# Down products of a routed tile: features split 128 and 48, five products in place of six

### Which function is being tuned?

```python
h = _layernorm(x, axis=-1) * (1 + cb) + sb          # 2048 tokens x 256
g = jnp.einsum('th,nfh->ntf', h, gate_w)            # 8 experts, F = 176
u = jnp.einsum('th,nfh->ntf', h, up_w)
e = jnp.einsum('ntf,nhf->nth', jax.nn.silu(g) * u, down_w)
routed = jnp.einsum('nth,tn->th', e, wmat)          # wmat: two weights a token
x = x + gb * (routed + shared)
```

### What was edited?

The down weights' 176 rows and the activation's 176 features are split in 128 and 48 rather than 88 and 88. The 48 rows of the weights are staged twice, in partitions 16 to 63 and 80 to 127, with zeros in 0 to 15 and 64 to 79; the second transpose takes the last 64 features into partitions 0 to 63. ScalarE writes their high part, and VectorE writes their low part into partitions 64 to 127 of the same tile. So one product of 128 rows covers low by high and high by high of the 48, and one of 80 rows covers high by low. The low part takes two VectorE operations, and the staging of the down weights three transfers, after zero fills by GpSimd.

```diff
+    HALF = P // 2
+    FB = F - P
+    GAP = HALF - FB
...
+            def pool_stage_rows(pool):
+                for r in range(2):
+                    pool.memset(wstage[r][:, W1 + D:], 0.0).then_inc(s_const, 1)
...
-                sp.dma_start(wstage[r][0:FH, W1:].rearrange("p (j n) -> p j n", j=2),
-                             down_t[ds(e, 1)].rearrange("o (j p) n -> p (o j) n", p=FH)).then_inc((s_est0_in, s_est1_in)[r], 16)
+                if e < 2:
+                    sp.wait_ge(s_const, 18 + e)
+                down = down_t[ds(e, 1)].rearrange("o f n -> f (o n)")
+                for to, of in ((wstage[r][:, W1:W1 + D], down[0:P]), (wstage[r][GAP:HALF, W1 + D:], down[P:F]),
+                               (wstage[r][HALF + GAP:P, W1 + D:], down[P:F])):
+                    sp.dma_start(to, of).then_inc((s_est0_in, s_est1_in)[r], 16)
...
-                act.activation(expert(e, 2, 0, W2), wstage[r][0:FH, W1:], ACT.Copy).then_inc(s_ew_hi, 1)
+                act.activation(expert(e, 2, 0, W2), wstage[r][:, W1:], ACT.Copy).then_inc(s_ew_hi, 1)
...
             def pe_tile_act(pe, t, r):
                 pe.wait_ge(s_ea_ready, t + 1)
-                for j in range(2):
-                    last = pe.transpose(ATb[r % 2][0:FH, j * P:(j + 1) * P], av[r % 2][:, j * FH:(j + 1) * FH], ident[:])
+                pe.transpose(ATb[r % 2][:, 0:P], av[r % 2][:, 0:P], ident[:])
+                last = pe.transpose(ATb[r % 2][0:HALF, P:2 * P], av[r % 2][:, F - HALF:F], ident[:])
                 last.then_inc(s_eat_done, 1)
 
             def pe_tile_down(pe, experts, t, r):
                 e = expert_of(pe, experts, r)
                 pe.wait_ge(s_ea_lo, t + 1)
-                for j in range(2):
-                    last = mm3(pe, EDN[r % 2][:, 0:D], parts(avT[r % 2], slice(None), j),
-                               (expert(e, 2, j * D, D), expert(e, 3, j * D, D)), j == 0, j == 1)
-                last.then_inc(s_edn_done, 1)
+                to, (hi, lo) = EDN[r % 2][:, 0:D], avT[r % 2]
+                mm3(pe, to, (hi[:, 0], lo[:, 0]), (expert(e, 2, 0, D), expert(e, 3, 0, D)), True, False)
+                pe.matmul(to, hi[0:HALF + GAP, 1], expert(e, 3, D, D, HALF + GAP), start=False, stop=False)
+                pe.matmul(to, hi[:, 1], expert(e, 2, D, D), start=False, stop=True).then_inc(s_edn_done, 1)
...
             def act_tile_act(act, t, r):
                 act.wait_ge(s_eat_done, t + 1)
-                act.activation(avT[r % 2][0], bank2(ATb[r % 2], P)[0:FH], ACT.Copy).then_inc(s_ea_hi, 1)
+                act.activation(avT[r % 2][0], bank2(ATb[r % 2], P), ACT.Copy).then_inc(s_ea_hi, 1)
...
-                dve.tensor_tensor(avT[q][1], bank2(ATb[q], P)[0:FH], avT[q][0].bitcast(F32), ALU.subtract).then_inc(s_ea_lo, 1)
+                hi, lo = avT[q]
+                dve.tensor_tensor(lo[:, 0], ATb[q][:, 0:P], hi[:, 0].bitcast(F32), ALU.subtract)
+                dve.tensor_tensor(hi[HALF:P, 1], ATb[q][0:HALF, P:2 * P], hi[0:HALF, 1].bitcast(F32), ALU.subtract).then_inc(s_ea_lo, 1)
```

More of the change, by code:

```diff
@@ L41, in adaln_block @@
     ROW = D + META
-    FH = F // 2
+    HALF = P // 2
+    FB = F - P
+    GAP = HALF - FB
     FT = [(f, min(P, FS - f)) for f in range(0, FS, P)]
     UNR = 3
-    assert D == KD * P == 256 and S == TT * P == 256 and NT % UNR == 0 and F <= 256
+    assert D == KD * P == 256 and S == TT * P == 256 and NT % UNR == 0 and 0 < FB <= HALF
     with ExitStack() as ctx:
@@ L1279, in adaln_block @@
             eT = [tuple(h[:, 0, q * S:(q + 1) * S].rearrange("p (k n) -> p k n", k=KD) for h in h2T) for q in range(4)]
-            avT = [tuple(h[0:FH, 1, q * S:(q + 1) * S].rearrange("p (k n) -> p k n", k=2) for h in h2T) for q in range(2)]
+            avT = [tuple(h[:, 1, q * S:(q + 1) * S].rearrange("p (k n) -> p k n", k=2) for h in h2T) for q in range(2)]
             sg = [wstage[q][:, 0:F] for q in range(2)]
@@ L1289, in adaln_block, with expert @@
             pad = exchange[:, 4 * ROW:5 * ROW]
-            def expert(e, part, at, n):
+            def expert(e, part, at, n, rows=P):
                 base = (0, W1, 2 * W1, 2 * W1 + W2)[part]
-                return experts_w[0:(P if part < 2 else FH), ds(e * WE + (base + at), n)]
+                return experts_w[0:rows, ds(e * WE + (base + at), n)]
             def bank2(t, n=256):
@@ L1306, in sp_weights @@
                              gu_t[:, ds(e, 1), :].rearrange("(k p) o n -> p k (o n)", p=P)).then_inc((s_est0_in, s_est1_in)[r], 16)
-                sp.dma_start(wstage[r][0:FH, W1:].rearrange("p (j n) -> p j n", j=2),
-                             down_t[ds(e, 1)].rearrange("o (j p) n -> p (o j) n", p=FH)).then_inc((s_est0_in, s_est1_in)[r], 16)
+                if e < 2:
[4 more added lines that the diff above has]
+                    sp.dma_start(to, of).then_inc((s_est0_in, s_est1_in)[r], 16)
             def act_weights(act, e):
                 r = e % 2
-                act.wait_ge((s_est0_in, s_est1_in)[r], 16 * (e - r) + 32)
+                act.wait_ge((s_est0_in, s_est1_in)[r], 64 * (e // 2 + 1))
                 if e == 0:
@@ L1328, in split_weights @@
                 eng.tensor_tensor(expert(e, 1, 0, W1), wstage[r][:, 0:W1], expert(e, 0, 0, W1).bitcast(F32), ALU.subtract)
-                eng.tensor_tensor(expert(e, 3, 0, W2), wstage[r][0:FH, W1:], expert(e, 2, 0, W2).bitcast(F32),
+                eng.tensor_tensor(expert(e, 3, 0, W2), wstage[r][:, W1:], expert(e, 2, 0, W2).bitcast(F32),
                                   ALU.subtract).then_inc((s_split_even, s_split_odd)[r], 1)
@@ L1459, in dve_tile_lo @@
                 dve.wait_ge(s_ea_hi, t + 1)
-                dve.tensor_tensor(avT[q][1], bank2(ATb[q], P)[0:FH], avT[q][0].bitcast(F32), ALU.subtract).then_inc(s_ea_lo, 1)
+                hi, lo = avT[q]
+                dve.tensor_tensor(lo[:, 0], ATb[q][:, 0:P], hi[:, 0].bitcast(F32), ALU.subtract)
+                dve.tensor_tensor(hi[HALF:P, 1], ATb[q][0:HALF, P:2 * P], hi[0:HALF, 1].bitcast(F32), ALU.subtract).then_inc(s_ea_lo, 1)
             def dve_row_of(dve, t):
-                dve.wait_ge(s_const, 18)
+                dve.wait_ge(s_const, 20)
                 tile_landed(dve, t)
@@ L1656, in _ @@
                     pool_setup(pool)
+                    pool_stage_rows(pool)
                     pool_rstd1(pool, 0, 1)
```

### Where does the old version spend its time?

The page is one execution under the profiler, slowest core; times in us unless marked ns, Lnnn a source line. Parts: engine busy times, 40 slices in busy tenths (PEclk is TensorE's granted clock), DMA queues, the critical chain, the costliest instruction groups (busy, mean ns, idle before and its releaser), DMA issues.

```text
span 286.9 us, 6248 instructions
## 1 busy us (share of the span) xinstructions
PE 261.6 (91%) x1836; PEld 242.4 (84%) x1836; DVE 195.0 (68%) x593; ACT 161.3 (56%) x429; POOL 127.5 (44%) x146
## 2 busy tenths in 40 slices
PE   1799999898999999999999759999999999999980
PEld 1797788897889999888989659989999999999980
DVE  2675875038988672786488746464788857868876
ACT  2437568878467574838336562455656556565530
POOL 3120313754172058858990844600545445444460
PEclk9999999999999999999999968999999999999997
DMA  7894006333331113232170223434753338475745
GB/s 237 277 345 108 0 9 220 95 103 104 103 100 59 37 39 111 75 98 91 45 235 3 75 74 127 155 90 123 201 161 108 121 108 282 151 256 169 208 130 195
DMA packets 29671, 37.50 MB, mean 131 GB/s; under 512 B 4308, under 2 KB 24255, under 8 KB 29640
## 3 DMA queue, kind: packets, MB, share of 16 engines
q1 hardware_dynamic: 25144, 28.24, 33.3%
q0 software_dynamic: 3216, 8.46, 7.9%
q10 hardware_dynamic: 1280, 0.41, 0.6%
HBM read 24.78 MB, written 12.71 MB: 131 GB/s over the span
## 4 chain that ended last, share of the span: by engine, by line
PE 76%; issue 6%; ACT 5%; DMA 4%; DVE 4%; POOL 3%; ACTq 1%; SPq 1%; DVEq 0%; POOLq 0%
PE bank L345 18%; PE bank L347 17%; PE bank L346 16%; PE bank L1140 4%; PE bank L1355 3%; PE bank L1377 3%; PE bank L1112 3%; PE bank L1132 2%; PE bank L1095 2%; PE bank L1123 2%; PE bank L1104 2%; DMA mh<-routed_out 1%; PE bank L1013 1%; DMA routed_out<-yo_all,dest 1%; DMA h2all<-routed_in 1%
## 5 line engine op out<-in xcount | busy, mean ns | idle before, releaser
L1482 POOL DMA_INDIRECT routed_out<-yo_all,dest x35 | 35.2, 1005 | 51.5 <-ACT yo_all L1426 34.7
L345 PE MATMUL bank<-experts_w,h2T_lo 128*128 (+1 forms) x156 | 50.6, 324 | 0.0
L347 PE MATMUL bank<-experts_w,h2T_hi 128*128 (+1 forms) x156 | 47.2, 303 | 0.0
L346 PE MATMUL bank<-experts_w,h2T_hi 128*128 (+1 forms) x156 | 47.0, 301 | 0.0
L708 POOL DMA_INDIRECT routed_in<-h2all,slot_u x32 | 31.7, 991 | 25.7 <-DVE slot_u L689 14.3
L345 PE MATMUL bank<-h2T_hi,wsgu_lo 128*128 128x256 f32 (+1 forms) x96 | 29.1, 303 | 2.9 <-issue 2.9
L346 PEld LDWEIGHTS bank<-experts_w,h2T_hi 128*128 128x128 f32 (+1 forms) x156 | 29.7, 190 | 0.0
L345 PEld LDWEIGHTS bank<-experts_w,h2T_lo 128*128 128x128 f32 (+1 forms) x156 | 29.6, 190 | 0.0
L347 PEld LDWEIGHTS bank<-experts_w,h2T_hi 128*128 128x128 f32 (+1 forms) x156 | 29.3, 188 | 0.0
L347 PE MATMUL bank<-h2T_hi,wsgu_hi 128*128 128x256 f32 (+1 forms) x96 | 28.1, 293 | 0.0
L346 PE MATMUL bank<-h2T_lo,wsgu_hi 128*128 128x256 f32 (+1 forms) x96 | 28.0, 292 | 0.0
(11 more groups left out here) (270 smaller groups left out, 780.8 us busy)
## 6 DMA issues: line engine op xcount, KB each, us to landing
h2all<-routed_in SPq DMA_DIRECT2D x39, 130.0 KB
wstage<-gu_t SPq DMA_DIRECT2D x8, 352.0 KB
res<-x SPq DMA_DIRECT2D x4, 512.0 KB, 9.1
mx<-modrow SPq DMA_DIRECT2D x8, 256.0 KB, 3.6
mh<-modrow SPq DMA_DIRECT2D x8, 256.0 KB
exchange<-routed_out SPq DMA_DIRECT2D x8, 256.0 KB
wmod_s<-w_mod SPq DMA_DIRECT2D x3, 512.0 KB, 10.0
out<-res SPq DMA_DIRECT2D x6, 256.0 KB
```

The lines of the kernel that those rows point to most:

```text
L345: pe.matmul(out_ap, l[1], r[0], start=start, stop=False)
L346: pe.matmul(out_ap, l[0], r[1], start=False, stop=False)
L347: return pe.matmul(out_ap, l[0], r[0], start=False, stop=stop)
L1482: pool.indirect_dma_start(out=routed_out, out_offset=bass.IndirectOffsetOnAxis(dest[:, t % 16:t % 16 + 1], 0), in_=yo[t % 6], in_offset=No ...
```

### What were the times without the change?

| what | before |
|---|---|
| time, median of 3 | 285.05 us |
| profiled execution, its own time | 288.81 us |
| profiled execution, span of the trace | 286.9 us, mean granted clock 0.982 |
| PE (TensorE matmul) busy | 261.6 us, 91%, 1836 instructions |
| PEld (TensorE weight load) busy | 242.4 us, 84% |
| DVE (VectorE) busy | 195.0 us, 68%, 593 instructions |
| ACT (ScalarE) busy | 161.3 us, 56% |
| POOL (GpSimd) busy | 127.5 us, 44% |
| chain that ended last, by engine | PE 76%, issue 6%, ACT 5%, DMA 4%, DVE 4%, POOL 3% |

### What happened to the run time?

New time over old: 0.9893, so faster.

| | before | after |
|---|---|---|
| time, median of 15 runs each, taken in turn | 286.39 us (284.38 to 289.72) | 283.22 us (281.12 to 284.81) |
| ratio after / before | | 0.9893, 95% interval 0.9868 to 0.9917 |
| profiled execution: own time / span | 288.81 / 286.9 us | 283.63 / 281.7 us |
| PE busy, instructions | 261.6 us, 1836 | 255.1 us, 1797 |
| DVE busy, instructions | 195.0 us, 593 | 203.2 us, 632 |

The change makes the kernel faster by 1.07%, or (1 - 0.9893) x 286.4 = 3.1 us; the ratio goes by fast runs alone, which leaves out the one run before of 289.72 us. The prediction was 280.8 / 285.05 = 0.985, 4.25 us less, which the interval excludes, and 283.22 us lies above the range's end of 282.9 us. The starting point has a part in that: the 285.05 us were the median of three runs, and fifteen runs of the same kernel have 286.39 us.

A forecast was written before the change was run, and what follows sets the result against it. The prediction took TensorE to bound the routed part: 285.05 us, less 4.7 us for the dropped products, plus 0.4 us of VectorE delay in the last steps, gave 280.75, say 280.8 us, range 279.6 to 282.9.

The forecast's parts named there:

- The cause of the gain: Routed tiles: TensorE is the limit, so dropping one of six down products saves 0.12 us a tile, 4.7 us over 39.
- the pace of 0.12 us: Routed tiles: down products of 128 or 80 rows should still follow each other after 0.12 us, overlapping like the up products.
- all of it on the path: Routed part: the whole saving of 39 x 0.12 = 4.7 us shortens the kernel while TensorE stays the limit.
- The allowance of 0.4 us for the end: Last steps of the routed part: VectorE, with 4.70 of 5.00 us of work, causes 0.4 us of delay.
- VectorE's price: Routed tiles: two low operations add 0.08 us a tile on VectorE; 1.75 us fits in the new 1.98 us step.
- The estimate from column counts: VectorE, routed tiles: from 0.34 us for 256 columns and 0.60 for 512, 128 columns hold it about 0.21 us.
- The staging in three transfers, the zero fills and the wider copies: Weight staging and copies: two extra transfers per expert, zero fills and wider copy lie early, off the path; 0 us.
- The strongest way to the other side: Routed loop: halves cost 0.41 us each without overlap, VectorE takes over, dense steps stretch; about 287.3 us, no separate chance given.

### Why was the prediction right in direction and too large?

The prediction said that TensorE bounds the routed tiles, that a down product is worth 0.12 us there, that two half operations of VectorE would cost 0.08 us a tile more and fit, and that 0.4 us would be lost at the end: 4.7 - 0.4 = 4.3 us less than 285.05 us, so 280.8 us. Measured were 283.22 us against 286.39 us, a ratio of 0.9893 (0.9868 to 0.9917), 3.1 us less.

**Of the 2.4 us between forecast and time, 1.3 us are the starting point and no step of the reasoning.** The 285.05 us were the median of three runs; fifteen runs of the same kernel have 286.39 us. The other 1.1 us are a gain put too high.

**The cause of the gain: right.** One down product of six gone takes the step of a routed tile from 2.11 to 2.00 us, TensorE busy without a gap up to 260 us. With nothing but one product left out of the kernel before, the step was 1.99 to 2.00 us too, and the ratio 0.9834 (0.9758 to 0.9909). Products of 80 and of 128 rows kept the pace of 0.12 us. By the start of the last scatter, the write to DRAM of the rows of tile 35 of 39, the changed kernel was 4.1 us ahead: 71.7 against 75.8 us from the first activation transpose. This is the main cause of the measured outcome.

**The step that failed: "all of it on the path".** Only the part up to the last scatter was. From there to the end the changed kernel took 15.5 us, the kernel before 14.5 us, so 1.1 us was given back and 3.0 us were left, about what the timed runs say. (Two further six-product kernels, one with two plain half operations and one with two stores held back, took 14.0 us, so what was given back is good to some 0.5 us.) The allowance of 0.4 us for the end was too small, and it was for VectorE's delay alone. The end hangs on VectorE's queue and on the load of the last rows as well, so the last four tiles' share of 39 x 0.12 didn't come through, and more was lost. It is not the split's doing alone: with only a product left out of the kernel before and VectorE's work untouched it took 15.9 us from the last scatter to the end, and there the load, at 5.24 us by the chain, set it.

**VectorE's price: mis-sized, 0.27 us a tile in place of 0.08 us.** The two half operations held it 0.61 us where the one had held it 0.34 us, and VectorE's load over the tiles rose from 53.42 to 64.72 us in 70 us. The estimate from column counts was sound for plain halves: with the kernel before given two low operations of 128 columns they held VectorE 0.39 us. What it missed is that the second half reads partitions 0 to 63 and writes 64 to 127, while the outputs before and behind it begin at partition 0. With that operation writing to 0 to 63 instead the following one started 0.20 us after it, and VectorE had 58.86 us; with the shift kept but another tile written the starts were 0.30 and 0.31 us apart and VectorE had 64.66 us. The Trainium skill, "VectorE: DVE Perf Modes", section "Two Vector instructions with no wait between them", has a model for this: an instruction whose output starts in another group of 32 partitions than the last output into the same memory starts only when all earlier ones have finished. By that rule the shifted operation is held, and so is the next one, which goes back to partition 0; the traces agree, since in the changed kernel each starts 0.29 and 0.32 us after one that lasts 0.28 us.

**What that price did.** It did not slow the tile loop, because VectorE's 1.67 us of work a tile before and 0.27 us more are 1.94 us, which still fits in a step of 2.00 us. It left VectorE late in the last tiles: TensorE stood 1.19 us for the low part of a summed tile, and the last step took 2.87 us in place of 1.41 us. With a single low operation in the changed kernel the last step was 1.40 us, with the shift taken away 1.47 us. About half of the growth was a collision with GpSimd: with GpSimd's closing residual work cut to one column the last step was 2.11 us, at a ratio of 0.9878 (0.9836 to 0.9921).

**What the price was worth in time is not settled.** The ratios of the kernels without it, 0.9867 (0.9803 to 0.9931) with one low operation and 0.9852 (0.9805 to 0.9899) without the shift, lean the right way but their intervals hold 0.9893. In their profiled executions VectorE's backlog was gone, yet the end came 16.2 us after the start of the last scatter, since the load of the last rows then set it and took 5.2 to 5.3 us rather than the 4.0 us of before. With the stores of two batches held back from that load it took 4.5 us, at a ratio of 0.9827 (0.9778 to 0.9875) with the shift away too; the same hold in the kernel before changed nothing (0.9991, 0.9953 to 1.0030). So VectorE's backlog and the load of the last rows stand nearly level behind the last scatter: taking one away uncovers the other. Why the load is still slower than before without those stores was not found; in that trace it landed at 274.5 us, but from 272.8 to 274.0 us it moved only 46 to 49 GB/s at a DMA share of 0.14 to 0.15, a late remainder.

**The rest.** The staging in three transfers, the zero fills and the wider copies were counted as 0. The start of the routed part shows no price for them: 192.0 to 195.6 us in the six traces with the new layout, 193.7 to 196.6 us in the four with the old one (the 196.6 us hold the stretch at a granted clock of 0.50). The strongest way to the other side, both halves at full length with VectorE taking over the loop, came half true: the halves did run one after the other, but at 0.28 us each, not 0.41 us. Its own sum was a little low: two operations of 0.41 us in place of one that holds the engine 0.34 us are 0.48 us more, not 0.41 us, and a dozen steps at 0.2 us give 287.45 us.

### What carries over to other kernels?

Value a saving on a full engine by the starts in its timeline, and count it only over the steps ahead of the last transfer that the end waits for (35 of 39 here); behind that, look for what runs level with the engine (here another engine's queue and a load) and price it by itself. When an operation is split, see which partitions its parts read and write: a part that writes elsewhere than its neighbours costs its full length and that of the one ahead, 0.61 us for two halves here, against 0.39 us in place. Take the starting time from as many runs as the comparison will use: three runs were 1.3 us off here, more than the gain was mis-sized by. VectorE went from 76% to 92% busy in the loop and still hid there; it showed at the first place where work was bunched.

### What did the runs show of the hardware?

- A shifted output on VectorE ends the overlap with both neighbours: starts 0.29 to 0.32 us apart for operations 0.28 us long, against 0.19 to 0.20 us unshifted; it made no difference which tile was written.
- A VectorE operation with both operands outside the accumulation banks was stretched by a GpSimd operation at its side: in the changed kernel from 0.34 to 1.23 us, while GpSimd worked from 267.60 to 268.88 us; with GpSimd's operations cut to one column the longest was 0.41 us. The Trainium skill, "SBUF — State Buffer", section "SBUF: two separate sides", tells of a pair of ports that GpSimd and a VectorE instruction in a 2-port mode or with two inputs in SBUF hold in turn, each for its whole instruction; the end of the long operation at 269.04 us, just behind GpSimd's, agrees with that.
- After 2.9 us without work TensorE came back at a granted clock of 0.50 (1.2 GHz) in the trace of before, and at 1.00 (2.4 GHz) in three others with idle times of 2.9 to 3.0 us at the same place. The stretch at 0.50 had products 0.21 us apart, against 0.12 us. A single pair of spans can't be compared without looking at this first.
- The load of the last rows, the same bytes each time, took 3.97 us by the chain in one kernel and 5.32 us in another; with two stores beside it held back it took 4.53 us in place of the 5.32 us, one trace of each.
